# Two staging tiles, three head slots and a new order of units in a two-layer graph kernel

## The edit

`NT`, the number of `stage` tiles, goes from 3 to 2, and `NS`, the number of `qk` slots, from 4 to 3. The waits that count the stores of a stage tile follow `NT` (32 per store, 3 stores of each tile in a group where there were 2). The list of a turn is new: the first loads of the next group's heads (L 0 to 2) stand behind Z 3 and Z 4, L 3 moves to the start of the turn, the load of `adj` stands behind Z 2, W 2 ahead of B 2, and the units of N, S, Q, T, V, H, M and C are interleaved in another way. The work of every unit is the same. The old list, is left out of the diff.

```diff
--- before.py
+++ after.py
@@ -37,8 +37,8 @@
 DC = D // P
 HPC = P // HD
 NQ = H
-NS = 4
-NT = 3
+NS = 3
+NT = 2
 EH = H // GB
 L = 2
 VW = HD + 1
@@ -57,31 +57,31 @@
 
 
     return [
...
+        (0, ("L", 3)), (0, ("S", 0)), (0, ("S", 1)), (0, ("L", 4)), (0, ("Q", 0)), (0, ("L", 5)), (-1, ("N", 1, 0)),
+        (0, ("L", 6)), (0, ("S", 2)), (-1, ("N", 1, 1)), (0, ("I", "xn")), (-1, ("N", 1, 2)), (0, ("L", 7)),
+        (0, ("T", 0)), (0, ("S", 3)), (0, ("Q", 1)), (-1, ("N", 1, 3)), (0, ("L", 8)), (0, ("T", 1)),
+        (-1, ("U", 1, 0)), (0, ("V", 0)), (0, ("S", 4)), (0, ("Q", 2)), (0, ("T", 2)), (0, ("L", 9)), (0, ("S", 5)),
+        (0, ("Q", 3)), (-1, ("N", 1, 4)), (0, ("Q", 4)), (0, ("L", 10)), (1, ("I", "xT")), (0, ("T", 3)),
+        (0, ("V", 1)), (0, ("V", 2)), (0, ("S", 6)), (0, ("L", 11)), (0, ("T", 4)), (0, ("Q", 5)), (0, ("S", 7)),
+        (1, ("Z", 0)), (0, ("Q", 6)), (-1, ("I", "x1")), (0, ("V", 3)), (0, ("S", 8)), (0, ("Q", 7)), (0, ("V", 4)),
+        (1, ("Z", 1)), (0, ("T", 5)), (-1, ("N", 1, 5)), (-1, ("U", 1, 1)), (0, ("S", 9)), (0, ("T", 6)),
+        (0, ("V", 5)), (0, ("Q", 8)), (0, ("I", "adjT")), (0, ("T", 7)), (0, ("S", 10)), (0, ("Q", 9)),
+        (-1, ("H", 1, 0)), (-1, ("M", 1, 0)), (0, ("S", 11)), (-1, ("U", 1, 2)), (0, ("T", 8)), (0, ("V", 6)),
+        (0, ("V", 7)), (-1, ("E", 1, 0)), (0, ("V", 8)), (0, ("Q", 10)), (0, ("Q", 11)), (0, ("T", 9)),
+        (1, ("P", 0)), (-1, ("H", 1, 1)), (-1, ("M", 1, 1)), (-1, ("H", 1, 2)), (0, ("T", 10)), (0, ("V", 9)),
+        (1, ("P", 1)), (0, ("T", 11)), (0, ("V", 10)), (-1, ("E", 1, 1)), (-1, ("H", 1, 3)), (1, ("P", 2)),
+        (1, ("Z", 2)), (0, ("V", 11)), (-1, ("C", 1, 0)), (0, ("X", 0)), (1, ("A", 0)), (-1, ("C", 1, 1)),
+        (0, ("X", 1)), (1, ("A", 1)), (-1, ("C", 1, 2)), (-1, ("C", 1, 3)), (0, ("D", 0)), (0, ("D", 1)),
+        (0, ("D", 2)), (1, ("A", 2)), (-1, ("F", 0)), (0, ("N", 0, 0)), (-1, ("F", 1)), (1, ("I", "adj")),
+        (-1, ("F", 2)), (0, ("N", 0, 1)), (-1, ("F", 3)), (-1, ("I", "store")), (-1, ("F", 4)), (0, ("N", 0, 2)),
+        (-1, ("F", 5)), (-1, ("F", 6)), (0, ("N", 0, 3)), (0, ("R", 0)), (1, ("Z", 3)), (0, ("U", 0, 0)),
+        (-1, ("F", 7)), (-1, ("F", 8)), (0, ("N", 0, 4)), (0, ("N", 0, 5)), (-1, ("F", 9)), (0, ("U", 0, 1)),
+        (-1, ("F", 10)), (1, ("L", 0)), (1, ("L", 1)), (0, ("H", 0, 0)), (0, ("U", 0, 2)), (-1, ("F", 11)),
+        (1, ("Z", 4)), (0, ("M", 0, 0)), (0, ("H", 0, 1)), (0, ("M", 0, 1)), (1, ("L", 2)), (0, ("E", 0, 0)),
+        (0, ("H", 0, 2)), (0, ("H", 0, 3)), (0, ("E", 0, 1)), (1, ("A", 3)), (0, ("C", 0, 0)), (0, ("C", 0, 1)),
+        (0, ("C", 0, 2)), (0, ("C", 0, 3)), (0, ("Y", 0)), (0, ("Y", 1)), (1, ("A", 4)), (0, ("I", "keep")),
+        (0, ("Y", 2)), (1, ("Z", 5)), (0, ("Y", 3)), (0, ("Y", 4)), (1, ("A", 5)), (0, ("Y", 5)), (1, ("B", 0)),
+        (1, ("B", 1)), (0, ("W", 0)), (0, ("W", 1)), (0, ("W", 2)), (1, ("B", 2)), (1, ("B", 3)),
     ]
 
 
@@ -374,7 +374,7 @@
 
                 c, j = divmod(q, HPC)
                 for i in (2 * c, 2 * c + 1):
-                    eng.wait_ge(st_qk[i % NT], g * (32 * 2) + 32 * (i // NT + 1))
+                    eng.wait_ge(st_qk[i % NT], g * (32 * (2 * DC // NT)) + 32 * (i // NT + 1))
                     alone(eng)
                 if some(n := g * NQ + q - NS + 1):
                     eng.wait_ge(s_mm, n)
@@ -503,7 +503,7 @@
                     if isinstance(g, int) and g == 0:
                         eng.wait_ge(ld_w0, 4 * 16)
                     eng.wait_ge(qk_mm, g * (2 * DC) + i + 1)
-                    if some(n := g * (32 * 2) + 32 * (i // NT)):
+                    if some(n := g * (32 * (2 * DC // NT)) + 32 * (i // NT)):
                         eng.wait_ge(st_qk[i % NT], n)
                     eng.activation(stage[:, i % NT, 0, :], proj_banks[i % 2][:, :], ACT.Identity,
                                    bias=bqk[:, side, c:c + 1]).then_inc(qk_sb, 1)
```

## The computation

```python
# block 0: 12-head masked attention (head width 32)
q, k, v = heads(x @ Wq + bq), heads(x @ Wk + bk), heads(x @ Wv + bv)
s = q @ k.T / sqrt(32) + beta * adj
s = where(adj > 0, s, -9e15)
x = layernorm(x + merge(softmax(s) @ v))
# block 1: two layers, h = x
for l in range(2):
    u_left, u_right = h @ (h @ W_left[l].T).T / sqrt(384), h @ (h @ W_right[l].T).T / sqrt(384)
    u = u_left * upper(adj, with diagonal) + u_right * upper(adj, without diagonal).T
    e = exp(u) * adj
    ctx = (e / (sum(e) + 1e-10)) @ (h @ W_lin[l].T + b_lin[l])
    h = relu((ctx - mean) / (std + 1e-3) * ln_a[l] + ln_b[l])
x = layernorm(x + h)
```

## The kernel as it stood

| | |
|---|---|
| time, median of 3 runs | 1635.42 us (1634.51 to 1637.01) |
| time of the profiled execution | 1636.96 us |
| span of the profiled execution | 1635.2 us |
| mean granted TensorE clock | 0.971 |
| PE busy | 1558.1 us, 95% |
| PE weight loads busy | 1374.0 us, 84% |
| DVE busy | 1167.9 us, 71% |
| ACT busy | 693.0 us, 42% |
| POOL busy | 298.5 us, 18% |
| DMA, mean rate over the span | 171 GB/s |

### One profiled run, no edit

How to read it: one execution, slowest core, us unless ns; L and a number is a source line. 1 busy time by engine, 2 the same in 40 slices (tenths; PEclk the granted TensorE clock), 3 DMA queues, 4 the chain that set the end, 5 groups by cost and what they waited for, 6 DMA issues and landing times.

```text
span 1635.2 us, 29257 instructions
## 1 busy us (share of the span) xinstructions
PE 1558.1 (95%) x9184; PEld 1374.0 (84%) x9184; DVE 1167.9 (71%) x2444; ACT 693.0 (42%) x1585; POOL 298.5 (18%) x272
## 2 busy tenths in 40 slices
PE   6899999999999999999999999999999999999874
PEld 5788889888888988888898888989888898888763
DVE  4646876868687686867768687686868768686755
ACT  1525435253453535445263544526344352534421
POOL 1411212112121211212111121211212121121110
PEclk9589999999999999999999999999999999999987
DMA  9635362645536355453635645354564626455110
GB/s 324 210 135 215 137 235 95 232 160 180 192 137 226 118 205 192 160 212 122 224 117 201 215 157 214 113 209 141 180 221 141 227 99 232 152 180 193 52 59 20
DMA packets 119498, 279.29 MB, mean 171 GB/s; under 512 B 8880, under 2 KB 21168, under 8 KB 119472
## 3 DMA queue, kind: packets, MB, share of 16 engines
q1 hardware_dynamic: 119472, 278.96, 48.0%
HBM read 153.10 MB, written 125.83 MB: 171 GB/s over the span
## 4 chain that ended last, share of the span: by engine, by line
PE 68%; issue 18%; POOL 6%; DVE 4%; DMA 3%; ACT 1%; SPq 0%; POOLq 0%; DVEq 0%; ACTq 0%
PE bank_p L793 28%; PE bank_o L863 10%; PE bank_o L793 6%; PE bank_t L850 5%; PE bank_s L841 4%; POOL hT_lo L469 4%; PE bank_c L922 4%; PE bank_s L793 3%; PE bank_u L922 3%; PE bank_c L933 2%; PE bank_p L933 2%; DMA adjT<-adjT_in 1%; POOL sc L483 1%; DVE st L693 1%; DVE xn L652 1%
## 5 line engine op out<-in xcount | busy, mean ns | idle before, releaser
L515 ACT ACTIVATE pr<-pr,nmax 128x128 f32<-128x128 f32 x768 | 244.8, 392 | 114.1 <-DVE nmax L620 112.3
L663 DVE TENSOR_TENSOR nT_lo<-bank_p,nT_hi 128x512 fp32r<-128x512 f32 x144 | 99.0, 687 | 162.0 <-ACT nT_hi L538 160.9
L793 PE MATMUL bank_p<-hT_hi,w_hi 128*128 128x512 f32 x432 | 180.7, 418 | 24.3 <-POOL hT_lo L469 22.9
L863 PE MATMUL bank_o<-v,prT 128*128 128x33 f32 x1536 | 200.2, 278 | 0.2
L863 PEld LDWEIGHTS bank_o<-v,prT 128*128 128x128 f32 x1536 | 197.5, 200 | 1.0 <-issue 1.0
L538 ACT ACTIVATE nT_hi<-bank_p 128x512 fp32r<-128x512 f32 x144 | 85.8, 596 | 214.2 <-PE bank_p L793 213.5
L793 PE MATMUL bank_p<-hT_hi,w_lo 128*128 128x512 f32 x432 | 172.0, 398 | 0.0
L793 PE MATMUL bank_p<-hT_lo,w_hi 128*128 128x512 f32 x432 | 171.9, 398 | 0.0
L447 POOL TENSOR_TENSOR xn<-xn,att 128x384 f32<-128x384 f32 x64 | 64.6, 1010 | 576.1 <-DVE att L633 576.1
L615 DVE SCALAR_TENSOR_TENSOR pr<-bank_s,bias 128x512 f32<-128x512 f32 x192 | 131.1, 683 | 47.1 <-PE bank_s L841 31.5
L523 ACT ACTIVATE prT<-bank_t 128x512 f32<-128x512 f32 x192 | 113.5, 591 | 72.9 <-PE bank_t L850 70.1
(11 more groups left out here) (145 smaller groups left out, 3661.2 us busy)
## 6 DMA issues: line engine op xcount, KB each, us to landing
qk_scr<-stage SPq DMA_DIRECT2D x192, 512.0 KB, 3.9
qk<-qk_scr SPq DMA_DIRECT2D x192, 512.0 KB, 4.6
cs<-xT_in SPq DMA_DIRECT2D x16, 768.0 KB, 4.9
xn<-xn_in SPq DMA_DIRECT2D x16, 768.0 KB, 6.1
out_dram<-xn SPq DMA_DIRECT2D x16, 768.0 KB, 4.8
pr<-out_dram SPq DMA_DIRECT2D x16, 768.0 KB, 4.3
out_dram<-cs SPq DMA_DIRECT2D x16, 768.0 KB, 3.9
adj<-adj_in SPq DMA_DIRECT2D x16, 256.0 KB, 2.7
```

The source lines that it names most:

```text
L515: last = eng.activation(pr[:, q % 3, b, :], pr[:, q % 3, b, :], ACT.Exp, bias=nmax[:, q % 3, b:b + 1])
L663: eng.tensor_tensor(nT_lo[:, m % 2, side, :], nh_bank(l, k)[:, :], nT_hi[:, m % 2, side, :].bitcast(F32), ALU.subtract).then_inc(n_lo_ok, 1)
L793: last = eng.matmul(out, a(c), b(c), start=(c == 0 and n == 0), stop=(c == DC - 1 and n == 2))
L863: last = eng.matmul(bank_o[:, cols], prT[:, q % 2, b, :], v[:, b, q, :], start=True, stop=True)
```

## Timing with the edit

The kernel now needs 0.71% more time.

| | before | after |
|---|---|---|
| time, median of 4 runs | 1636.14 us (1634.51 to 1637.01) | 1647.24 us (1646.48 to 1649.40) |
| ratio, 95% interval | | 1.0071 (1.0054 to 1.0089) |
| span of the profiled execution | 1635.2 us | 1645.3 us |
| mean granted TensorE clock | 0.971 | 0.974 |
| DVE busy | 1167.9 us | 1159.5 us |

What follows compares the result with a forecast made beforehand. The prediction took PE, busy 95% of the span, to bound the kernel. Minus 3 to 6 us at the `hT_lo` wait and plus 3 to 6 us at T 4 and the third N gave 1634 us, range 1619 to 1652.

Steps and rivals of the forecast that it cites:

- W 2 ahead of B 2: Second layer's first N, waiting for the last `hT_lo` piece: an earlier third cast saves 3 to 6 us in 15 turns.
- the likeliest case: Whole kernel: faster by over 0.2%, chance 0.37, against 0.30 for within 0.2% and 0.33 for slower by over 0.2%.
- the direction: Whole kernel: forecast of 1634 us, with faster by over 0.2% at 0.37 and slower by over 0.2% at 0.33.
- the terms of the sum: Whole kernel: minus 3 to 6 us at the `hT_lo` wait, plus 3 to 6 us at T 4 and the third N.
- the rival that was priced at 1650 us: Head loads land late each turn, T and V wait too: 1 us a turn; slower by over 0.2% had chance 0.33.
- The new interleaving: N 0 to N 3 packed together: T 4 and third N wait 0.2 to 0.4 us a turn, 3 to 6 in all.
- H 3 close ahead of C 0: At H 3 and C 0 in the turn: their closeness costs a few tenths of a us more.
- a pair of V units further apart: At the V units in the turn: the wider spacing gives back the few tenths lost at H 3 and C 0.
- Sum: minus 3 to 6, plus 3 to 6: Whole kernel: the `hT_lo` gain and the loss at T 4 and the third N, giving 1634 us.
- Loads should hold nothing up, or a few tenths in some turns: Head loads with three slots, following the scores of head q-3: no PE wait, or a few tenths in some turns.
- the margins of 1 us and more that were counted: Between S 0 and S 3 and later pairs: 6 to 9 us PE work against a 4.6 us load, about 1 left.
- With two stage tiles the copy of A 2 waits for the store of A 0, which is issued three products earlier: Stage tile reuse at A 2: the A 0 store is issued three products earlier; no cost was put in the sum.

## Review

### Why the prediction was wrong

It forecast 1634 us, with a range of 1619 to 1652 that held the 1647.24 us; the likeliest case and the direction were wrong. That the range held it is owed to its width: the terms of the sum reach from 1632 to 1638 us only, and the rival that was priced at 1650 us, late loads in each turn, did not happen.

The main cause of the slowdown: in the new list VectorE has other work to do just when it should empty a PSUM bank that TensorE needs two products later. With three units moved later on VectorE alone (the first mask behind the emptying of the second linear product, one normalisation behind the split of the last q or k projection, and F 6, a step of the second layer's output, behind the split of the fourth left/right product), and nothing else, the time fell from 1647.24 to 1636.98 us; against the kernel before, measured beside each, the loss fell from 11.1 to 2.0 us. The turn fell from 97.14 to 96.44 us, 0.70 x 15 = 10.5 us. The second cause is the second stage tile: with three tiles again, and the new list, the time fell to 1642.57 us (the loss from 11.1 to 7.6 us).

Point by point:

- W 2 ahead of B 2 was to take 3 to 6 us out of the wait for `hT_lo`: right. The wait fell from 22.9 to 18.4 us in total. As forecast, W 0 set it: the chain of three casts and three subtractions stayed serial.
- The new interleaving was to make T 4 and the third N wait, 3 to 6 us in all: the sum was about right, the places were not. By the starts of the units, from the scores of the second head up to A 0 the new turn loses some 0.24 us that it had won at its beginning (3.6 us in 15 turns), but in waits of under 0.15 us at six or more units of S, T and V; neither T 4 nor the third N stands out. With the earlier gain at `hT_lo` they cancel: up to A 2 the turn is 0.1 us ahead of the old one.
- H 3 close ahead of C 0 was to cost a few tenths, and a pair of V units further apart to give them back: neither shows. From V 11 to the end of C 0, the two units of TensorE that close this stretch in both lists, it takes 1.27 us after and 1.34 before.
- "Sum: minus 3 to 6, plus 3 to 6", a gain at `hT_lo` and an equal loss at T 4 and N, with nothing for VectorE and nothing for the start: this is the step that failed. It left out the second half of the turn, from N 3 on, where the list had also been rearranged. For ACT the queue was followed (exponentials delay evictions), for DVE it was not. Three waits of 0.14, 0.30 and 0.23 us a turn stand there, 0.67 x 15 = 10 us. Nothing in the waits of before pointed at those places, since there were none; they had to be found by laying DVE's order in the new list beside PE's.
- "Loads should hold nothing up, or a few tenths in some turns": right in the steady turn. The old list with the small buffers kept 96.52 us a turn against 96.54, and the wait of PE for head loads was 3.4 us in total against 4.1, all of it in the first 100 us. So the rival that the prediction named, late loads at 1 us a turn, did not happen, though a load took 5.2 us at the median instead of 4.6: the margins of 1 us and more that were counted held.
- "With two stage tiles the copy of A 2 waits for the store of A 0, which is issued three products earlier", and so costs nothing: wrong at the start of the kernel. In the steady turn attention, transposes and products stand between A 0 and A 2; in the first group the projections follow one another, ACT waits 6.8 us for that store, and PE 5.0 us for DVE, which empties the bank behind ACT. Scores begin at 41.05 us, and at 36.49 us with large buffers in the same list. That is 4.6 us that the sum did not have; the new list by itself brings the scores forward by 2.0 us (38.48 before), so 2.6 are left against the kernel before.
- The cost at the start depends on the order of SyncE's queue: with the stores Z 3 and Z 4 behind the loads of the next heads, as in the old list, the first scores begin at 48.56 us, and the total is 1647.08 us although the steady turn is not longer. The DMA engines are full in that stretch (share 1.02 from 28 to 41 us), the fourth store goes out behind three loads of 512 KB, and the copy that needs its tile starts 9.2 us after the issue, against 5.5 us where the store goes first. No run moved this store alone: that its place is what separates 48.56 from 41.05 us is read from the two traces and not shown by itself.

Two mechanisms of the chip bear on it. VectorE's instructions start in the order of its stream, whatever is ready: the emptying of `bank_o` was due at about 604.3 us and ran at 605.21 us behind a mask of 0.68 + 0.43 us. By the Trainium skill, TensorE: Matmul & The Clock Gate, section "Architectural detail", ScalarE and VectorE are strict first-in first-out queues; this trace agrees. And a VectorE cast that takes 0.43 us alone takes 1.43 us while a GpSimd subtraction of 1.31 us runs, so moving the third cast forward could save the 0.36 us in which GpSimd stood idle ahead of the last subtraction, and no more; after the change the last two subtractions run back to back, 2.67 us for both. By the Trainium skill, SBUF — State Buffer, section "SBUF: two separate sides", GpSimd and VectorE, in a mode that uses both ports or with two inputs in SBUF, share a port pair under an exclusive lock that is held for a whole instruction. The trace is near to that: the cast begins 0.16 us after the subtraction (520.96 and 520.80 us), and the 1.15 us left of the subtraction and the cast's own 0.43 would make 1.58 us, against 1.43 measured.

How the parts add up: the three moves alone took 10.3 us off the changed kernel and the large buffers alone 5.2 us, 15.5 us in sum; both together gave 1647.24 - 1633.44 = 13.8 us. Taken against the kernel before that was measured beside each, the gains are 9.2 and 4.1 us, 13.2 in sum before rounding, and 12.6 together: they add up within the noise. With both costs gone the new list took 1633.44 us, 1.5 us less than the kernel before (ratio 0.9987, 0.9977 to 0.9996). That is not the worth of TensorE's order alone, since one of the three moves, F 6 behind N 3, is in neither list. So the change was at most a small gain with two costs beside it, and only one of them came from the buffers that were cut.

### What to carry to other kernels

When one list orders all engines, moving a unit changes every engine's queue: check for each PSUM bank that the instruction which empties it still stands at the head of its engine's queue when the product ends, and not just that the product's own engine is well ordered. A few tenths of a us per bank did not show here in busy shares or in the waits of the matmuls. The waits of the weight loads name them, but do not price them: the three rows add up to 15.0 us (6.0 + 5.3 + 3.7), the turns gave back 10.5, and a fourth row of 5.9 us stands there before the change as well. The price is read from the length of the turn. A buffer that is free in the steady state has to be priced again in the first round, where the work that used to hide its store is missing, and together with the order of the queue that issues the store.

### What the runs showed of the hardware

The granted TensorE clock falls to the lower of its two levels (1.2 of 2.4 GHz) in every kernel at the start and at the end, and not for the same length. In the kernel before, from 40 to 95 us:

```profile
40.00:95.00 55.00, 47.76 (x215) 43.60 (x216) 32.33 (x57) 25.63 (x67) 24.97 (x16) 0.57 0.51 175
```

There it is 0.57 of full speed on average, though PE is busy 47.76 of 55 us; it follows a start in which PE waited for weights, projections and loads. All the full turns from the second on have the full clock. The stretch from 1500 to 1625 us (busy us of each engine, granted clock, DMA share and GB/s), first in the kernel with the three units moved on VectorE, then in the one with the large buffers as well:

```profile
1500.00:1625.00 125.00, 98.30 (x564) 83.95 (x562) 77.26 (x174) 38.97 (x90) 14.17 (x14) 0.90 0.16 59
```

```profile
1500.00:1625.00 125.00, 98.99 (x543) 83.89 (x542) 76.10 (x171) 36.80 (x85) 14.15 (x14) 0.87 0.13 45
```

Near the end PE has gaps, about 26 us of these 125 without a matmul. From the first scores of the last group to the last matmul these two profiled executions took 123.6 and 126.8 us with the same work in the same order, and the second had the lower clock: 3.2 us, as much as the experiments were to tell apart. That is why the turns, which within one run differ among themselves by no more than 0.3 us under the full clock from the third on, were the better measure, and the totals were taken from medians.
